# Moving projections, gate and norm work between steps, and idle products ahead of the first scores

**Profile.** The page is one execution under the profiler, slowest core; times in us unless marked ns, Lnnn a source line. Parts: engine busy times, 40 slices in busy tenths (PEclk is TensorE's granted clock), DMA queues, the critical chain, the costliest instruction groups (busy, mean ns, idle before and its releaser), DMA issues. The chain is left out here.

```text
span 108.5 us, 2762 instructions; the slowest of 8 cores (104.5 to 108.5 us)
## 1 busy us (share of the span) xinstructions
PE 92.6 (85%) x925; PEld 68.8 (63%) x925; DVE 76.1 (70%) x383; ACT 65.0 (60%) x144; POOL 66.3 (61%) x91
## 2 busy tenths in 40 slices
PE   5977895979999999489999998399999379979680
PEld 2334593947687887278658876298688257656570
DVE  4566868997968799989497599095995963056241
ACT  5024865999779597827996775267878462730310
POOL 8658669897147498915081989643639899002910
PEclk9999999999999999975999999999999985999999
DMA  2999992000000000000000000001000001000011
GB/s 56 141 181 288 292 354 102 0 0 0 3 6 0 0 9 0 3 0 0 6 0 0 0 9 0 0 0 48 6 0 0 0 3 54 0 3 0 0 48 48
DMA packets 3214, 4.51 MB, mean 42 GB/s; under 512 B 256, under 2 KB 2432, under 8 KB 3200
## 3 DMA queue, kind: packets, MB, share of 16 engines
q1 hardware_dynamic: 3200, 4.34, 14.6%
HBM read 3.81 MB, written 0.52 MB: 40 GB/s over the span
## 5 line engine op out<-in xcount | busy, mean ns | idle before, releaser
L680 DVE CUSTOM_DVE_ANT_0 score<-psS,relA 128x128 f32<-128x128 f32 (+1 forms) x128 | 36.8, 352 | 9.1 <-PE psS L959 8.1
L343 POOL TENSOR_TENSOR score<-negmax,score 128x256 f32<-128x256 f32 (+1 forms) x32 | 25.8, 828 | 24.1 <-DVE negmax L680 24.1
L510 ACT ACTIVATE prob<-psB 128x512 f32<-128x512 f32 x48 | 27.1, 592 | 17.1 <-PE psB L866 16.7
L866 PE MATMUL psB<-cst,score 128*128 128x128 f32 x192 | 29.3, 291 | 0.7 <-ACT prob L510 0.6
L866 PEld LDWEIGHTS psB<-cst,score 128*128 128x128 f32 x192 | 22.3, 148 | 8.7 <-issue 6.4
L502 ACT ACTIVATE score<-score,negmax 128x128 f32<-128x128 f32 (+1 forms) x52 | 20.1, 447 | 4.9 <-DVE negmax L680 4.9
L956 PE MATMUL psS<-kM,qT 32*128 32x128 f32 x128 | 10.2, 320 | 6.2 <-issue 3.9
L956 PEld LDWEIGHTS psS<-kM,qT 32*128 32x128 f32 x128 | 6.6, 182 | 10.8 <-issue 6.3
L996 PE MATMUL psQ<-prob,vst 128*32 128x256 f32 (+1 forms) x256 | 13.1, 347 | 0.0
L959 PE MATMUL psS<-kM,qT 32*128 32x256 f32 x128 | 11.0, 381 | 0.0
L680 DVE DVE_READ_ACCUMULATOR2_ANT negmax<- 128x1 f32 x128 | 10.6, 82 | 0.0
(11 more groups left out here) (128 smaller groups left out, 139.8 us busy)
## 6 DMA issues: line engine op xcount, KB each, us to landing
relA<-in_rel_qk SPq DMA_DIRECT2D x4, 512.0 KB, 10.5
cst<-in_consts SPq DMA_DIRECT2D x1, 704.0 KB, 10.2
xin<-in_x SPq DMA_DIRECT2D x4, 128.0 KB, 6.5
out<-yo SPq DMA_DIRECT2D x3, 128.0 KB, 1.8
cst<-in_consts SPq DMA_DIRECT2D x1, 256.0 KB, 10.1
cst<-in_consts SPq DMA_DIRECT2D x1, 200.5 KB, 4.3
out<-yo SPq DMA_DIRECT2D x2, 64.0 KB, 1.6
```

The source lines that it names most:

```text
L343: ins = nc.gpsimd.tensor_tensor(rows, top, rows, ALU.subtract)
L510: nc.scalar.activation(prob[:, g % HELD, i], bank[f"psB{i % 2}"][:], ACT.Exp).then_inc(s_prob, 1)
L680: ins = nc.vector.tensor_tensor_reduce(out=score[:, g % 2, j, keys], in0=bank[f"psS{j}"][:, keys], in1=relA[:, n % HEADS, SEQ - (t + 1) * ...
L866: return nc.tensor.transpose(dst, src, ident)
```

**Old kernel.**

- time, median of 2 runs: 110.31 us (109.75 to 110.86)
- profiled execution: its own time: 110.28 us
- profiled execution: span of its slowest core (core 2): 108.5 us
- spans of the 8 cores: 104.5 to 108.5 us
- mean granted TensorE clock of the cores: 0.967 to 0.997
- busy share TensorE / VectorE / ScalarE / GpSimd: 85% / 70% / 60% / 61%

**Computes.**

```python
xn = _layernorm(x)
# block s
h = ln1(xn); q, k, v = split(h @ in_proj_w.T + in_proj_b)
attn = softmax(q @ k.T / sqrt(8) + causal_rel_pos_bias)
y = xn + (attn @ v) @ out_w.T + out_b
s = y + relu(ln2(y) @ w1.T + b1) @ w2.T + b2
# gate g
xr = mu_r * xn + (1 - mu_r) * xn_prev; xk = mu_k * xn + (1 - mu_k) * xn_prev
g = silu(sigmoid(xr @ W_r.T) * (square(relu(xk @ W_k.T)) @ W_v.T))
return x + s * g
```

**Modification.** Idle products: 14 instead of 11 at the start, and new ones in two places, 3 between `turn_normed(0)` and `project_qk(0)` and 4 between `project_qk(0)` and the first scores. Projections: `project_qk(2)` and `project_qk(3)` go one step earlier (to the ends of steps 5 and 9), with their `queries`, `keys` and `keys_apart`; `values(1)`, `relu_k(1)`, `differences(1)`, `square(1)` and the two `mix(1, ...)` go behind them. Norm: `power2` and `norm2` of sequence 2 stand behind GpSimd's `less_max(14)`, no longer ahead of `less_max(15)`, and `turn_middle(LATE)` stands behind `weigh_values(6)` and the third turning, no longer ahead of them. MLP and gate of sequence 1: `down_half(1)` and `gate_down(1)` go from step 14 to 13, `gates(1)` from 14 to 15, `without_down(0)` and `without_down(1)` from steps 10 and 14 to 8 and 12.

```diff
--- before.py
+++ after.py
@@ -60,7 +60,9 @@
 HELD = 4
 
 
-WARM_PRODUCTS = 11
+WARM_PRODUCTS = 14
+TURN_PRODUCTS = 3
+FIRST_PRODUCTS = 4
 HOLD_PRODUCTS = 4
 
 
@@ -404,10 +406,9 @@
             pool.wait_ge(s_cqk, 16)
             keys_apart(0)
             for s in range(ALL_GROUPS):
-                for b, at in chains(s):
-                    if at == 2:
-                        power2(b)
-                        norm2(b)
+                if s in (7, 11):
+                    power2(s // GROUPS - 1)
+                    norm2(s // GROUPS - 1)
                 less_max(s)
                 if s == 0:
                     power(2, BATCHES, 3)
@@ -420,22 +421,25 @@
                 if s == 5:
                     square(0)
                 if s == 6:
+                    keys_apart(2)
+                if s == 7:
                     differences(1)
-                if s == 7:
-                    keys_apart(2)
+                if s == 8:
+                    without_down(0)
                 if s == 10:
+                    keys_apart(3)
+                if s == 11:
                     square(1)
-                if s == 11:
-                    keys_apart(3)
                 if s == 12:
+                    without_down(1)
                     finish(0)
+                if s == 14:
+                    power2(LATE)
+                    norm2(LATE)
                 if s == 15:
                     finish(1)
-                for b, at in chains(s):
-                    if at == 0 and b < LAST:
-                        residual(b)
-                    if at == 5:
-                        without_down(b)
+                if s in (5, 9, 13):
+                    residual(s // GROUPS - 1)
             residual(LAST)
             without_down(LATE)
             power2(LAST)
@@ -551,8 +555,6 @@
                 if s == 5:
                     tanh_r(0)
                 if s == 6:
-                    values(1)
-                if s == 7:
                     queries(2)
                     keys(2)
                 if s == 8:
@@ -560,8 +562,6 @@
                 if s == 9:
                     hidden(0, 1)
                 if s == 10:
-                    relu_k(1)
-                if s == 11:
                     queries(3)
                     keys(3)
                 if s == 12:
@@ -571,6 +571,10 @@
                     hidden(1, 1)
                 if g >= 0:
                     exponentiate(g, 0)
+                    if s == 6:
+                        values(1)
+                    if s == 10:
+                        relu_k(1)
                     exponentiate(g, 1)
                 if s == 8:
                     tanh_y(0)
@@ -797,8 +801,10 @@
                         turn_back(b)
                     if at == 1:
                         middle_stats(b)
-                    if at == 5:
-                        gate_down(b)
+                if s == 10:
+                    gate_down(0)
+                if s == 13:
+                    gate_down(1)
                 if s == 0:
                     for b in range(2, BATCHES):
                         token_stats(b)
@@ -816,14 +822,14 @@
                     mix(0, xrT, C_MR, s_xr, s_rps)
                 if s == 6:
                     product(0)
-                if s == 7:
-                    mix(1, xkT, C_MK, s_xk, s_kps)
                 if s == 8:
                     gates(0)
+                    mix(1, xkT, C_MK, s_xk, s_kps)
+                if s == 9:
                     mix(1, xrT, C_MR, s_xr, s_rps)
                 if s == 12:
                     product(1)
-                if s == 14:
+                if s == 15:
                     gates(1)
 
             turn_heads(LAST, 1)
@@ -1060,17 +1066,15 @@
             keep_warm(WARM_PRODUCTS)
             pe.wait_ge(s_cqk, 16)
             turn_normed(0)
+            keep_warm(TURN_PRODUCTS)
             project_qk(0)
+            keep_warm(FIRST_PRODUCTS)
             for s in range(ALL_GROUPS):
                 scores(s)
                 if s >= TURN_LAG:
                     turn_scores(s - TURN_LAG, 0)
                     turn_scores(s - TURN_LAG, 1)
-                if s == 15:
-                    turn_middle(LATE)
-                    turn_scores(s - TURN_LAG, 2)
-                    weigh_values(6)
-                elif s % 2 == 1 and s >= 3:
+                if s % 2 == 1 and s >= 3:
                     weigh_values((s - 3) // 2)
                     turn_scores(s - TURN_LAG, 2)
                 if s == 0:
@@ -1088,7 +1092,7 @@
                     project_v(1)
                 if s in (6, 10, 14):
                     attend(s // GROUPS - 1)
-                if s in (7, 11):
+                if s in (7, 11, 15):
                     turn_middle(s // GROUPS - 1)
                 if s in (8, 12):
                     up(s // GROUPS - 2, 0)
@@ -1102,16 +1106,20 @@
                     weigh_bias()
                 if s == 4:
                     mix_r(0)
+                if s == 5:
+                    project_qk(2)
                 if s == 6:
                     mix_y(0)
-                    project_qk(2)
                 if s in (8, 12):
                     up(s // GROUPS - 2, 1)
-                if s in (10, 14):
-                    down_half(s // GROUPS - 2, 0)
-                    down_half(s // GROUPS - 2, 1)
+                if s == 9:
+                    project_qk(3)
                 if s == 10:
-                    project_qk(3)
+                    down_half(0, 0)
+                    down_half(0, 1)
+                if s == 13:
+                    down_half(1, 0)
+                    down_half(1, 1)
                 if s == 11:
                     mix_r(1)
                 if s == 12:
```

**Effect.** The edit saved 5.9% of the run time.

The new kernel takes 103.67 us (median of 11 runs, 103.25 to 104.36) against 110.41 us for the kernel before (10 runs). The ratio is 0.9414 with a 95% interval of 0.9372 to 0.9457, so about 6.5 us are gone. The profiled execution took 104.31 us, with a span of 102.5 us on its slowest core, core 1.

A forecast was written before the change was run, and what follows sets the result against it. The prediction took TensorE to bound the kernel's middle: 6.2 us of waits plus 3.4 us of clock, less 0.8 us for the start, made 8.8 us, of which it kept 6.8 us, giving 103.5 us, range 100.5 to 107.5 us.

The forecast's parts named there:

- The clock: Behind the first and third TensorE waits the granted clock falls to 0.72 and 0.57; without idling the falls go, 3.4 us won.
- The waits: TensorE idling ahead of the first scores of sequences 2 and 3 and the turning at step 15: 6.2 us won.
- the step behind it: In the kernel's middle TensorE is busy nearly all the time, so what it idles there goes straight into the end.
- The allowance for new waits: GpSimd's and VectorE's new order opens some waits, and the clock may fall elsewhere: 8.8 us cut to 6.8 us.
- The start: More idle products ahead of the first scores delay them; VectorE's wait for a load takes some back: 0.8 us lost.
- The premise that three more products add 1.3 us: At the start, eleven idle products take 4.87 us, 0.44 each, so three more push the start back by about 1.3 us.
- The other side: Moved GpSimd work holds up VectorE, equal waits and clock falls return, the longer start stays: 111.5 us; no separate chance given.

**Why the prediction came out right, and where its terms were off.**

The forecast was 103.5 us, and 103.67 us was measured. The mechanism was right; that the total came so close is in part luck, as two of its terms were off and made up for each other. **The main cause is the one it named: TensorE no longer idles ahead of the scores of sequences 2 and 3 and of the turned norm of sequence 2, and this saves part of the idle time and the falls of TensorE's clock that idling drew.** With the new order alone, and none of the new idle products, the kernel took 103.04 us against 109.29 us before, a ratio of 0.94, the same as the whole change (0.9414).

- *The clock, forecast at 3.4 us.* The forecast read the falls behind two of the waits off one core and took them to go with the idling. This mechanism was right, and the size close. When the old kernel kept its order and its waits but ran idle products in them, its time fell to 0.9722 of before: 3.0 us from the clock alone (1.8 to 4.2 by the interval). The Trainium skill, page "TensorE: Matmul & The Clock Gate", section "What's actually happening", says that TensorE's clock is halved when the array has been idle and is full when it has been busy. The traces agree in part: where the norm of sequence 2 was put back to its old place, 32 products right behind a wait of 2.30 us took 2.74 us on a core with a granted clock of 0.66, but 1.51 us on another core of that execution that had waited 2.29 us and kept its clock; where the wait was filled, they took 1.51 us.
- *The waits, forecast at 6.2 us.* This term was too large, and the step behind it did not hold, that what TensorE idles goes straight into the end: 6.1 us of idling gave back 3.3 us. What was counted is the idle time in front of an instruction; what is won is how much earlier the work behind it can run. On core 0, which had no large fall in either trace, all three waits won 104.5 - 101.2 = 3.3 us. The kernel goes in 16 steps, one for each group of scores. By step 11 the first wait (1.76 us, ahead of the scores of sequence 2) had won 0.28 us: 0.74 us went into a new wait for a buffer, since the change put ScalarE's `values(1)` behind an exponential, 0.41 us into a wait for ScalarE's exponentials, and the rest into small delays. The second (2.06 us, ahead of the scores of sequence 3) was won in full, 2.14 us from step 11 to step 12. The third (2.30 us, ahead of the turned norm of sequence 2) won about 0.76 us: with the first two waits shortened, step 15 came up against ScalarE and VectorE, with 0.47 us in one wait and the rest in products that run stretched (the first seven score products of that step took 1.00 us, where eight take 0.50 us otherwise).
- *The allowance for new waits, 2.0 us.* It was kept for waits that GpSimd's and VectorE's new order would open and for falls elsewhere, and no number stood behind its size. The new order did open waits of its own, but the three of them stand behind ScalarE, and VectorE shows only in the stretched products. With the start's 0.8 us, 2.8 us were set aside against the 6.2 us; on core 0 the waits lost 6.1 - 3.3 = 2.8 us on the way. That is why the total, 6.8 us forecast against about 6.5, came out well although the waits were counted in full, and that the two sizes meet is luck.
- *The start, forecast to cost 0.8 us.* The idle products do cost: put alone into the old kernel they gave 109.88 us against 109.50 us, a ratio of 1.0052 (1.0004 to 1.0101), so about half a microsecond, with an interval that takes in the 0.8 us charged. On core 0 nothing of it was left soon after: the first scores came at 9.74 us instead of 8.86, but step 3 began at 20.50 us in both kernels, as VectorE no longer waited 0.82 us for a load. The premise that three more products add 1.3 us held only on some cores: fourteen took 1.49 us longer than eleven had on core 6 (5.73 against 4.24 us), but 0.06 us longer on core 7 (4.93 against 4.87 us). The products came 0.43 us apart at first and about 0.2 us apart later, on core 1 from 4.1 us on and on core 2 only behind 6.3 us. They are no part of the gain.
- *The other side, 111.5 us.* Here the moved work would open new waits as long as the old ones, with the same falls, and only the longer start would stay. New waits did open, but the longest of them is 0.74 us, not 2 us, and on the slowest core of the trace none of the three (0.41, 0.47 and 0.74 us) has a fall behind it; 90 of 96 cores have a mean clock of 0.993 or more, where before 7 of 120 had.

The two groups of moves are worth about the same. With the projections of sequences 2 and 3 put back, the kernel took 105.94 us; with the norm of sequence 2 and the MLP and gate of sequence 1 put back, 105.48 us, both against 103.67 us for the whole change. Behind the wait that returned, each showed a granted clock of 0.66 on a core that fell.

**What to carry to other kernels.**

Price a wait of TensorE in two parts, the idle time and the fall of the clock behind it, and test them apart by filling the wait with idle products; here that alone gave 3.0 us (1.8 to 4.2) of about 6.5, and it needs no reordering. Of the idle time itself count only what the engines behind it can use: look at what VectorE and ScalarE do in the next step before a wait is counted in full. In the kernel before, the slowest of the eight cores was each time one with a mean clock of 0.969 or less, so read the clock of every core and not one trace alone.

**What was not expected.**

- The same wait draws a fall on some cores and not on others: in one execution of the kernel before, with the same three waits on all of them, core 0 had no large fall, core 1 one and core 2 two. Which cores fall changes from execution to execution; what differs between them was not found.
- The fall that is left stays open, and the new idle products are a suspect. In 6 of 12 executions of the new kernel one core has a mean clock of 0.983; in the one that was traced the fall lies at 14 to 17 us, behind a wait of 0.64 us ahead of the scores of step 1. The kernel before with nothing but the new idle products shows the same wait and the same fall on its core 5 (11.05 us, and a granted clock of 0.53 at 14 to 17 us):

```profile
11.28 1.95 PE L962 MATMUL psS<-kM,qT 32*128 32x128 f32 x7 [0.64 <-DVE negmax L684]
```

```profile
11.05 1.95 PE L958 MATMUL psS<-kM,qT 32*128 32x128 f32 x7 [0.64 <-DVE negmax L682]
...
14.00:17.00 3.00, 3.00 (x18) 3.00 (x16) 3.00 (x19) 1.57 (x3) 3.00 (x3) 0.53 0.81 300
```

None of the 24 traced cores of the three kernels without these products has a fall there (the kernel before, the new order alone, the waits filled); of the 32 traced cores of the four kernels with them, these two have. Yet core 3 of the new kernel waited 0.62 us there and kept its clock, and so did core 3 of the kernel before behind 0.64 us. Two cores are too few to call it shown that the idle products bring this fall.
